# Row maxima copied once and placed by DMA, queries stored by key head, key loads moved behind a block's end

## The chip, the cores and the metric

The kernel runs on one core of one Trainium2 chip. The metric is the device time of one execution in microseconds, lower is better. Its engines are TensorE (PE), VectorE (DVE), ScalarE (ACT), GpSimd (POOL) and SyncE (SP); here SP issues every DMA. Each engine works through its own list of instructions in order and waits on semaphores for the others.

## The reference

A decoder layer in float32 for 2 sequences of 256 tokens, width 512. Three parts follow each other, each with a residual sum and a layer norm: a Mamba-2 block (128 heads of 64, 8 groups, chunks of 128), a cross attention and a mixture of three experts. The change lies in the cross attention:

```python
NUM_HEADS, NUM_KV_HEADS, HEAD_DIM = 32, 8, 16      # context: 2 x 512 tokens
q = (query @ Wq).reshape(b, sq, 32, 16);  k, v = (key @ Wk), (value @ Wv)   # 8 key heads
k = jnp.repeat(k, 4, axis=1);             v = jnp.repeat(v, 4, axis=1)
probs = softmax(einsum('bhqd,bhkd->bhqk', q, k) * 16 ** -0.5)
out = einsum('bhqk,bhkd->bhqd', probs, v).reshape(b, sq, 512) @ Wo
x = layernorm(x + out)
```

## The kernel before

`decoder_program` builds two blocks, one after the other: `ssm_block` (the Mamba-2 part and, at its end, keys and values of the cross attention from `EarlyInputs`) and `attention_ffn_block` (queries, attention, experts). A block ends when all five engines have reached its end.

**Scores in bfloat16.** Queries and keys are each split in three bfloat16 parts. A score is the sum of six products of a query part and a key part (`TERMS`); these are stacked along the contraction, six times 16 rows, so one matmul of 96 rows gives it (`ROWS` = 96). For that, `k_st` (three buffers, one per key head in a ring) holds six copies of 16 rows of key parts, and `q_st` six of query parts for the 4 query heads of that key head. Both are filled from DRAM (`k_parts_d`, `q_parts_d`): the splits are stored there and read back in the stacked order, six DMAs for each buffer.

**Row maxima.** The softmax subtracts each query row's maximum. `row_scores` computes scores with the queries on the partitions, DVE reduces them (`row_max`, negated), POOL splits the 16 columns of maxima in three bfloat16 parts (`split_max`), and PE (`max_rows`) turns them into 12 rows of the PSUM tile `odd_ps`: three rows for each of the 4 query heads. ACT (`max_row`) copies these 12 rows into `q_st` below the 96 rows, once for each of the 4 heads with a mask (`head_mask`) as scale, so that head h sees its own three rows and zeros elsewhere. `k_st` has ones there. `scores` contracts over 108 rows and so gives scores less their maximum; ACT takes the exponential (`exps`), and `values` multiplies with the values.

**Order per key head** (PE's `head(kv)`, steps n = 0 to 7): `values(kv, n)`, `scores(kv, n + 2)` (from n = 6 on those of kv + 1), `row_scores` of the next head or the next but one, which run 7 steps ahead (`AHEAD`), and at n = 3 `max_rows(kv + 1)`; then `turn_pv`. ACT copies the 4 masked rows of kv + 1 in two pairs, after the exponentials of steps 4 and 5.

**SP's order.** At the end of `ssm_block` it stores `k_parts`, waits for that store, issues `load_keys` for heads 0 to 2 (18 DMAs) and reaches the block's end. In the second block it loads three constants (`ident`, `ident_b`, `head_mask`), for which PE waits before its first transposes; then it stores query parts (tile 0, then tiles 1 to 3), loads `q_st` of heads 0 to 2, issues `wo`, nine small inputs and the two expert weights `w1`, `w2` (3 MB each), and then, for heads 3 to 7, waits until the scores of head kv - 3 are done and issues 6 key and 6 query loads.

**The query stage** ahead of the heads: 16 transposes of `x_acc` (line 1465), 4 groups of f32 products with `wq` (line 1475), and for each group a split by ACT and DVE (lines 1260, 1322, 1262, 1325), whose last step counts `part3_done`.

Of the kernel before, what the change touches and what calls it, by code (L numbers as in the profile page):

```python
# [6 lines left out]
ACT = mybir.ActivationFunctionType  # L7
AX = mybir.AxisListType
F32 = mybir.dt.float32
# [47 lines left out]
TERMS = ((0, 0), (0, 1), (1, 0), (1, 1), (0, 2), (2, 0))  # L57
# [13 lines left out]
class EarlyInputs:  # L71

    def __init__(self, nc, ctx):
# [10 lines left out]
        self.ctxT, self.wk, self.wv, self.wq = place(CT), place(KVW), place(KVW), place(D)  # L84
        self.k_parts = ctx.enter_context(nc.sbuf_tensor("k_parts", [P, 3, CT], BF16))
# [22 lines left out]
def ssm_block(nc, A, x_acc, early):  # L108
# [4 lines left out]
    with ExitStack() as ctx:  # L113
# [15 lines left out]
        ident = sb("ident", [P, P])  # L129
# [100 lines left out]
        def _(sp):  # L230
# [90 lines left out]
            for name, dst in (("wk", early.wk), ("ctxT", early.ctxT), ("wv", early.wv), ("wq", early.wq)):  # L321
                sp.dma_start(dst, A[name]).then_inc(early.loaded, 16)
# [544 lines left out]
        def _(pe):  # L867
# [173 lines left out]
            def keys(b):  # L1041
                pe.wait_ge(early.loaded, 4 * 16)
# [32 lines left out]
def attention_ffn_block(nc, A, x_acc, early):  # L1075


    q_parts_d = nc.dram_tensor("q_parts_d", [3, D, T], BF16).ap()

    with ExitStack() as ctx:  # L1080
# [14 lines left out]
        ident = sb("ident2", [P, P])  # L1095
        ctxT, wq = early.ctxT, early.wq
        v_tok, k_st, st_in = early.v_tok, early.k_st, early.st_in
        head_mask = sb("head_mask", [P, REP])
# [12 lines left out]
        ident_b = sb("ident_b2", [P, P], BF16)  # L1111
# [3 lines left out]
        q_st = [sb(f"q_st{i}", [P, REP, T], BF16) for i in range(RING)]  # L1115
        nmax = sb("nmax", [P, RING, TT, REP])
# [32 lines left out]
        const_in = sem("const_in")  # L1149
        wo_in = sem("wo_in"); w1_in = sem("w1_in"); w2_in = sem("w2_in"); small_in = sem("small_in")  # L1150
        q_out = sem("q_out"); out_done = sem("out_done2")
# [22 lines left out]
        def _(sp):  # L1174
            sp.dma_start(ident[:], A["ident"]).then_inc(const_in, 16)
            sp.dma_start(ident_b[:], A["ident_b"]).then_inc(const_in, 16)
            sp.dma_start(head_mask[:], A["head_mask"]).then_inc(const_in, 16)

            def load_queries(kv):
                s = kv % RING  # L1180
                for i, (qj, _) in enumerate(TERMS):
                    sp.dma_start(q_st[s][AD * i:AD * (i + 1)],
                                 q_parts_d[qj, kv * REP * AD:(kv + 1) * REP * AD].rearrange("(h d) t -> d h t", h=REP)
                                 ).then_inc(st_in[s], 16)

            for j, (first_tile, tiles) in enumerate(((0, 1), (1, KD))):
                sp.wait_ge(part3_done, tiles)
                for part in range(3):
                    sp.dma_start(q_parts_d[part, first_tile * P:tiles * P].rearrange("(k p) t -> p k t", p=P),
                                 q_parts[:, part, first_tile:tiles]).then_inc(q_out, 16)  # L1190
                sp.wait_ge(q_out, 3 * 16 * (j + 1))
                for kv in ((0, 1), (2,))[j]:
                    load_queries(kv)
# [8 lines left out]
            sp.dma_start(w2[:], A["w2"]).then_inc(w2_in, 16)  # L1202
            for kv in range(RING, KVH):
# [9 lines left out]
        def _(pool):  # L1213
            nc.gpsimd.memset(minus_half[:], -0.5).then_inc(halves_set, 1)
            pool.wait_ge(halves_set, 1)
            pool.wait_ge(early.v_done, 3)
# [36 lines left out]
        def _(act):  # L1253
# [23 lines left out]
            act.wait_ge(const_in, 3 * 16)  # L1277
# [449 lines left out]
```

## Time and profile before

| | us |
|---|---|
| median of 3 runs (lowest, highest) | 1090.53 (1087.94, 1092.82) |
| the profiled execution | 1088.29 |
| its span, first to last instruction | 1086.5 |
| busy: PE / DVE / ACT / POOL | 996.3 / 819.8 / 626.3 / 416.6 |
| DVE's 128 reductions of row maxima (line 1332) | 82.5 |
| mean granted TensorE clock | 0.97 of 2.4 GHz |

The Mamba-2 block fills the span to about 804 us, the query stage and the first maxima run to 849, the eight heads to 967, and output projection and experts to the end. The page's slices show PE at 90% or more nearly everywhere, with the exception of the slices around 800 to 840 us. The times of rows are counted from the first instruction of the profiled execution; "released by" is the last thing for which an idle engine waited.

### The profile page before, as it was taken

What the parts mean: (1) busy time and instruction counts of PE and PEld (TensorE: products, weight loads), DVE (VectorE), ACT (ScalarE), POOL (GpSimd) and SP (SyncE); (2) the same over time, 40 slices, a digit from 0 to 9 for tenths busy, and PEclk for the clock granted to TensorE, in tenths of its full rate; (3) what the DMA queues carried; (4) which work ended last, traced back from release to release, by engine and by line L of the source; (5) the groups of instructions that cost most, each with busy time, mean ns of one, the idle gap of its engine ahead of it and who ended that gap; (6) DMA issues with size and microseconds to landing.
All of it is one profiled execution on the core that took longest, in us unless ns stands there. A gap on an engine that the chain in (4) does not pass through costs nothing. (4 is left out here: it accounts for less than half of the span.)

```text
span 1086.5 us, 18803 instructions
## 1 busy us (share of the span) xinstructions
PE 996.3 (92%) x5746; PEld 706.6 (65%) x5746; DVE 819.8 (75%) x1336; ACT 626.3 (58%) x1076; POOL 416.6 (38%) x332
## 2 busy tenths in 40 slices
PE   5589999999999999999999999999947988889997
PEld 4467877878778787788878778788732222235443
DVE  6898888979989997998998889787616667624424
ACT  4587667576575767667676675774302577740210
POOL 1046546546554564564565465366500001000001
PEclk9899999999999999999999999999967799999999
DMA  5645434534444443444344335351014611000001
GB/s 179 212 142 157 165 114 138 168 123 143 160 120 135 158 146 130 149 133 153 120 160 164 122 129 177 123 213 49 1 54 153 279 31 37 23 1 1 0 1 39
DMA packets 46463, 127.68 MB, mean 118 GB/s; under 512 B 7520, under 2 KB 13280, under 8 KB 45792
## 3 DMA queue, kind: packets, MB, share of 16 engines
q1 hardware_dynamic: 46432, 127.29, 35.5%
q8 instruction: 17, 0.28, 0.1%
q14 instruction: 14, 0.11, 0.0%
HBM read 123.47 MB, written 3.80 MB: 117 GB/s over the span
## 5 line engine op out<-in xcount | busy, mean ns | idle before, releaser
L884 PE MATMUL proj_ps<-h_hi,w_hi 128*128 128x512 f32 x568 | 229.4, 404 | 0.6 <-DVE w_lo L644 0.6
L654 DVE SCALAR_TENSOR_TENSOR conv_acc<-proj_ps,conv_w,conv_acc 128x510 f32<-128x510 f32 (+2 forms) x237 | 176.8, 746 | 61.2 <-ACT conv_acc L429 37.6
L884 PE MATMUL proj_ps<-h_hi,w_lo 128*128 128x512 f32 x568 | 222.0, 391 | 0.0
L884 PE MATMUL proj_ps<-h_lo,w_hi 128*128 128x512 f32 x568 | 221.6, 390 | 0.0
L354 POOL TENSOR_TENSOR y_tmp<-y_tmp,gate 128x512 f32<-128x512 f32 x64 | 130.1, 2033 | 224.8 <-DVE y_tmp L693 224.8
L429 ACT ACTIVATE conv_acc<-proj_ps,conv_b,conv_w 128x512 f32<-128x512 f32 x79 | 61.2, 775 | 161.8 <-PE proj_ps L884 161.4
L644 DVE TENSOR_TENSOR w_lo<-w_raw,w_hi 128x512 fp32r<-128x512 f32 x144 | 136.7, 971 | 12.9 <-ACT w_hi L421 12.9
L884 PEld LDWEIGHTS proj_ps<-h_hi,w_lo 128*128 128x128 f32 x568 | 106.6, 188 | 23.7
L884 PEld LDWEIGHTS proj_ps<-h_hi,w_hi 128*128 128x128 f32 x568 | 106.7, 188 | 22.7 <-issue 1.2
L884 PEld LDWEIGHTS proj_ps<-h_lo,w_hi 128*128 128x128 f32 x568 | 107.0, 188 | 20.2
L1332 DVE TENSOR_REDUCE nmax<-max_ps 128x1 f32<-128x512 f32 x128 | 82.5, 686 | 31.7 <-PE max_ps L1486 30.3
L347 POOL TENSOR_TENSOR off_mat<-off_mat,cb_off 128x512 f32<-128x512 f32 x64 | 82.8, 1294 | 60.8 <-DVE cb_off L720 60.8
L366 POOL TENSOR_TENSOR sq_sum<-sq_sum,sq 128x512 f32<-128x512 f32 x56 | 79.2, 1414 | 64.2 <-ACT sq L474 64.2
L965 PE MATMUL out_ps<-wo_hi,y_hi 128*128 128x512 f32 x256 | 99.9, 390 | 0.0
L965 PE MATMUL out_ps<-wo_lo,y_hi 128*128 128x512 f32 x256 | 99.6, 389 | 0.0
L965 PE MATMUL out_ps<-wo_hi,y_lo 128*128 128x512 f32 x256 | 99.6, 389 | 0.0
L359 POOL TENSOR_TENSOR y_lo<-y_tmp,y_hi 128x512 fp32r<-128x512 f32 x64 | 86.7, 1354 | 22.5 <-ACT y_hi L469 22.5
L699 DVE SCALAR_TENSOR_TENSOR wo_lo<-wo_raw,gnorm,wo_hi 128x512 fp32r<-128x512 f32 x64 | 86.5, 1351 | 5.1 <-ACT wo_hi L462 5.1
L949 PE MATMUL y_ps<-m_mat,hc 128*64 128x128 f32 x1024 | 81.9, 281 | 8.1 <-DVE hcd L676 5.0
L421 ACT CAST w_hi<-w_raw 128x512 fp32r<-128x512 f32 x144 | 87.4, 609 | 1.5 <-PE proj_ps L884 1.5
L480 ACT ACTIVATE m_mat<-m_mat,acs_tok 128x128 f32<-128x128 f32 x256 | 80.2, 389 | 2.0 <-DMA m_mat<-acs_rows 2.0
L685 DVE TENSOR_TENSOR m_mat<-m_mat,cb 128x1024 f32<-128x1024 f32 x64 | 78.0, 1218 | 3.7 <-ACT m_mat L487 3.5
(249 smaller groups left out, 1612.8 us busy)
## 6 DMA issues: line engine op xcount, KB each, us to landing
w_raw<-in_w_main SPq DMA_DIRECT2D x72, 512.0 KB, 3.3
m_mat<-acs_rows SPq DMA_DIRECT2D x64, 512.0 KB, 5.1
wo_raw<-in_w_out SPq DMA_DIRECT2D x32, 512.0 KB, 3.3
off_mat<-exp_acs SPq DMA_DIRECT2D x64, 256.0 KB, 4.2
w<-in_w SPq DMA_DIRECT2D x2, 3072.0 KB, 16.9
q_st<-q_parts_d SPq DMA_DIRECT2D x48, 64.0 KB, 2.3
early_space<-in_ctxT SPq DMA_DIRECT2D x1, 2048.0 KB, 9.1
k_st<-k_parts_d SPq DMA_DIRECT2D x48, 32.0 KB, 1.8
```

The costliest lines, as they stand in the source:

```text
L347: nc.gpsimd.tensor_tensor(off_mat[:, u % 2], off_mat[:, u % 2], cb_off[:].unsqueeze(1).to_broadcast([P, 2, NB, P]), ALU.mult).then_inc(off ...
L354: nc.gpsimd.tensor_tensor(y_tmp[:, u % 2, :], y_tmp[:, u % 2, :], gate[:, u % 2, :], ALU.mult).then_inc(gated, 1)
L359: nc.gpsimd.tensor_tensor(y_lo[:, u % 2, :], y_tmp[:, u % 2, :], y_hi[:, u % 2, :].bitcast(F32), ALU.subtract).then_inc(y_lo_done, 1)
L421: nc.scalar.copy(w_hi[:, n % WR].rearrange("p k o -> p (k o)"), w_raw[:, j % WR, n % 2].rearrange("p k o -> p (k o)")).then_inc(w_hi_done, 1)
L480: ins = nc.scalar.activation(m_mat[:, 2 * u, cols], m_mat[:, 2 * u, cols], ACT.Abs, scale=-1.0, bias=acs_tok[:, c, bass.ds(g * HG + 2 * u, ...
L644: nc.vector.tensor_tensor(w_lo[:, n % WR].rearrange("p k o -> p (k o)"), w_raw[:, n // 2 % WR, n % 2].rearrange("p k o -> p (k o)"), w_hi[ ...
L654: ins = nc.vector.scalar_tensor_tensor(acc[:, :, k:], src[:, :, :SEQ - k], conv_w[:, col, KC - 1 - k], acc[:, :, k:], ALU.mult, ALU.add)
L699: nc.vector.scalar_tensor_tensor(wo_lo[:, u % 2, :], wo_raw[:, u // 2 % 2, u % 2, :], gnorm[:, bass.ds(g * U + u, 1)], wo_hi[:, u % 2, :]. ...
L884: ins = nc.tensor.matmul(ps[:], w[:, n % WR, k, :], h[:, k, :], start=k == 0 and i == 0, stop=k == KD - 1 and i == 2)
L949: nc.tensor.matmul(y_ps[rows, cols], hc[:, u % 2, c, rows], m_mat[:, 2 * u + hh, cols], start=True, stop=c % 2 == 0)
L965: ins = nc.tensor.matmul(out_ps[t][:], y[:, u % 2, t * P:(t + 1) * P], w[:, u % 2, :], start=u == 0 and i == 0, stop=u == U - 1 and i == 2)
L1332: nc.vector.tensor_reduce(nmax[:, s, t, 2 * m + i:2 * m + i + 1], max_ps[:, i, :], AX.X, ALU.max, negate=True).then_inc(smax_done, 1)
```

## The change

1. `ident` and `ident_b` are loaded in the first block (in `EarlyInputs`) and used by the second; `head_mask` is gone. PE's wait for constants at the second block's start is gone.
2. The wait for the store of `k_parts` and the key loads move behind the end of the first block: `load_keys(0)` stands first in the second block, `load_keys(1)` and `load_keys(2)` stand behind the query loads of heads 0 and 1.
3. The columns of `wq` are ordered by key head, then dimension, then query head. The queries of one key head are stored by 3 DMAs of 64 rows (24 stores in all, 6 before), and `TERMS` is reordered so that a `q_st` is loaded by 3 DMAs of 48, 32 and 16 rows (6 before).
4. ACT copies the 12 rows of maxima once, into `m_rows`, after the exponential of step 4. POOL sets the lower rows of `q_st` to zero at the start. SP's `load_maxima(kv)` waits for that copy and issues 4 DMAs of 3 rows by 1 KB, each into one head's columns of `q_st`. PE's `scores(kv, 0)` waits for these DMAs. `load_maxima(0)` and `load_maxima(1)` stand behind the issue of `w2`; the later ones behind the key and query loads of the next head.
5. PE's `max_rows(kv + 1)` moves from step 3 to step 2.

```diff
-TERMS = ((0, 0), (0, 1), (1, 0), (1, 1), (0, 2), (2, 0))
+TERMS = ((0, 0), (1, 0), (2, 0), (0, 1), (1, 1), (0, 2))
+Q_RUNS = ((0, 3), (3, 2), (5, 1))
...
             sp.dma_start(early.k_parts_d.rearrange("j p t -> p j t"), early.k_parts[:]).then_inc(early.k_out, 16)
-            sp.wait_ge(early.ones_set, RING)
-            sp.wait_ge(early.k_out, 16)
-            for kv in range(RING):
-                load_keys(sp, early, kv)
             sp.wait_ge(vec_step, V["ln"])
...
-            sp.dma_start(ident[:], A["ident"]).then_inc(const_in, 16)
-            sp.dma_start(ident_b[:], A["ident_b"]).then_inc(const_in, 16)
-            sp.dma_start(head_mask[:], A["head_mask"]).then_inc(const_in, 16)
+            sp.wait_ge(early.ones_set, RING)
+            sp.wait_ge(early.k_out, 16)
+            load_keys(sp, early, 0)
+            def store_queries(kv):
+                j, half = kv // 2, slice(kv % 2 * REP * AD, (kv % 2 + 1) * REP * AD)
+                for part in range(3):
+                    sp.dma_start(q_parts_d[kv, part].rearrange("d h t -> (d h) t"), q_parts[half, part, j]
+                                 ).then_inc(q_out[kv % 2], 16)
             def load_queries(kv):
                 s = kv % RING
-                for i, (qj, _) in enumerate(TERMS):
-                    sp.dma_start(q_st[s][AD * i:AD * (i + 1)],
-                                 q_parts_d[qj, kv * REP * AD:(kv + 1) * REP * AD].rearrange("(h d) t -> d h t", h=REP)
-                                 ).then_inc(st_in[s], 16)
...
+                for first, run in Q_RUNS:
+                    sp.dma_start(q_st[s][AD * first:AD * (first + run)],
+                                 q_parts_d[kv, 0:run].rearrange("j d h t -> (j d) h t")).then_inc(st_in[s], 16)
+            def load_maxima(kv):
+                s = kv % RING
+                sp.wait_ge(m_row_done, kv + 1)
+                for h in range(REP):
+                    rows = slice(ROWS + 3 * h, ROWS + 3 * h + 3)
+                    sp.dma_start(q_st[s][rows, h, :], m_rows[rows, :]).then_inc(max_in, 16)
+            sp.wait_ge(part3_done, 1)
+            store_queries(0)
+            store_queries(1)
+            sp.wait_ge(q_out[0], 3 * 16)
+            load_queries(0)
+            load_keys(sp, early, 1)
+            sp.wait_ge(q_out[1], 3 * 16)
+            load_queries(1)
+            load_keys(sp, early, 2)
+            sp.wait_ge(part3_done, 2)
+            store_queries(2)
+            store_queries(3)
+            sp.wait_ge(q_out[0], 2 * 3 * 16)
+            load_queries(2)
+            sp.wait_ge(part3_done, KD)
+            for kv in range(4, KVH):
+                store_queries(kv)
             sp.dma_start(wo[:], A["wo"]).then_inc(wo_in, 16)
...
             sp.dma_start(w2[:], A["w2"]).then_inc(w2_in, 16)
+            sp.wait_ge(zero_set, RING)
+            load_maxima(0)
+            load_maxima(1)
...
             for kv in range(RING, KVH):
                 sp.wait_ge(sc_ready, 8 * (kv - RING + 1))
                 load_keys(sp, early, kv)
                 load_queries(kv)
+                load_maxima(kv - 1)
+            load_maxima(KVH - 1)
...
+            for s in range(RING):
+                nc.gpsimd.memset(q_st[s][ROWS:P], 0.0).then_inc(zero_set, 1)
...
-            def max_row(kv, s, h):
+            def max_rows(kv):
                 act.wait_ge(mT_ready, kv + 1)
                 rows = slice(ROWS, ROWS + MROWS)
-                nc.scalar.activation(q_st[s][rows, h, :], odd_ps[rows, :], ACT.Copy, scale=head_mask[rows, h:h + 1]
-                                     ).then_inc(m_row_done, 1)
+                nc.scalar.copy(m_rows[rows, :], odd_ps[rows, :]).then_inc(m_row_done, 1)
...
                 for n in range(2, 8):
                     exps(kv, n)
-                    if n in (4, 5) and more:
-                        for h in (2 * n - 8, 2 * n - 7):
-                            max_row(kv + 1, (s + 1) % RING, h)
+                    if n == 4 and more:
+                        max_rows(kv + 1)
...
-            pe.wait_ge(const_in, 3 * 16)
             turn(x_acc, xT_ready, 4)
...
                 if n == 0:
-                    pe.wait_ge(m_row_done, REP * kv + REP)
+                    pe.wait_ge(max_in, REP * 16 * (kv + 1))
...
-                    if rest and n == 3:
+                    if rest and n == 2:
                         max_rows(kv + 1, s1)
```

## Rows read from the trace of the kernel before

**Rows 1.** SP's DMA issues in order of time: start, duration, what, count.
```profile
791.81 0.39 SPq L326 DMA_DIRECT2D k_parts_d<-k_parts  x1
795.50 8.21 SPq L104 DMA_DIRECT2D k_st<-k_parts_d  x18
...
819.48 5.49 SPq L1182 DMA_DIRECT2D q_st<-q_parts_d  x12
...
834.88 0.43 SPq L1194 DMA_DIRECT2D wo<-in_wo  x1
...
840.27 0.43 SPq L1202 DMA_DIRECT2D w<-in_w  x1
```

**Rows 2.** PE in order of time, with idle time before and its releaser.
```profile
806.76 1.97 PE L1465 MATMUL sc_ps<-ident,x_acc 128*128 128x128 f32 x8 [15.86 <-DMA head_mask<-in_head_mask]
...
843.82 1.91 PE L1507 MATMUL sc_ps<-q_st,k_st 108*128 108x512 bf16 x4
...
849.48 1.08 PE L1521 MATMUL pv_ps<-probs,v_kv 128*32 128x256 f32 x8
```

**Rows 3.** DVE, then ACT, in order of time.
```profile
816.09 0.69 DVE L1325 TENSOR_TENSOR q_parts<-probs,q_parts 128x512 bf16<-128x512 f32 x1 [0.68 <-ACT q_parts L1262]
...
840.20 2.40 ACT L1267 ACTIVATE q_st<-odd_ps,head_mask 12x512 bf16<-12x512 f32 x4 [12.25 <-PE odd_ps L1496]
...
902.20 1.02 ACT L1272 ACTIVATE probs<-sc_ps 128x1024 f32<-128x1024 f32 x1 [0.54 <-PE sc_ps L1507]
```

**Rows 4.** PE: `values` at steps 0 and 3 of head 3, step 0 of head 4.
```profile
897.89 0.64 PE L1521 MATMUL pv_ps<-probs,v_kv 128*32 128x256 f32 x8
...
902.53 0.64 PE L1521 MATMUL pv_ps<-probs,v_kv 128*32 128x256 f32 x8
...
912.83 0.64 PE L1521 MATMUL pv_ps<-probs,v_kv 128*32 128x256 f32 x8
```

**Rows 5.** PE's waits: total, times, longest; first of 860 to 941, then to 957 us.
```profile
PE pv_ps L1521 <- ACT probs L1272: 10.2, 12, 1.0
...
PE pv_ps L1521 <- ACT probs L1272: 12.8, 14, 1.4
PE max_ps L1486 <- DMA q_st<-q_parts_d: 0.9, 2, 0.7
```

**Rows 6.** POOL in order of time: memsets at the start, a split's first and last instructions.
```profile
0.78 2.73 POOL L337 MEMSET k_st<- 128x1024 bf16 x3
...
838.10 0.21 POOL L1228 CAST m_parts<-nmax 128x16 bf16<-128x16 f32 x1 [32.67 <-DVE nmax L1332]
...
901.82 0.21 POOL L1236 CAST m_parts<-m_rest 128x16 bf16<-128x16 f32 x1
```

**Rows 7.** Stretches: us, PE busy (count), granted clock, DMA share, GB/s.
```profile
792.00:794.00 2.00, 0.00 (x0) 0.90 0.65 247
...
810.00:812.00 2.00, 2.00 (x7) 0.84 0.00 0
853.00:855.00 2.00, 2.00 (x8) 0.50 1.06 451
855.00:857.00 2.00, 2.00 (x21) 0.99 0.98 418
...
968.00:970.00 2.00, 2.00 (x11) 0.50 0.00 0
```

**Rows 8.** Query stores of line 1189, from SBUF: issue to landing.
```profile
DMA to landing us min/median/max: 1.7/2.2/3.9
```

**Rows 9.** DMA issues of 780 to 870 us: what, KB each, us to landing.
```profile
wo<-in_wo SPq DMA_DIRECT2D x1, 1024.0 KB, 5.2
...
ident<-in_ident SPq DMA_DIRECT2D x1, 64.0 KB, 1.7
vision<-in_vision SPq DMA_DIRECT2D x1, 64.0 KB, 4.7
```

**Rows 10.** Expert weights w1 and w2: issue to landing.
```profile
DMA to landing us min/median/max: 13.3/16.9/20.5
```

More of the change, by code:

```diff
@@ L84, in __init__ @@
         self.ctxT, self.wk, self.wv, self.wq = place(CT), place(KVW), place(KVW), place(D)
+        self.ident = ctx.enter_context(nc.sbuf_tensor("ident", [P, P], F32))
+        self.ident_b = ctx.enter_context(nc.sbuf_tensor("ident_b", [P, P], BF16))
         self.k_parts = ctx.enter_context(nc.sbuf_tensor("k_parts", [P, 3, CT], BF16))
@@ L126, in ssm_block @@
         out_ps = [bank("out_ps%d" % t) for t in range(TT)]
-        ident = sb("ident", [P, P])
+        ident = early.ident
         causal = sb("causal", [P, P])
@@ L320, in _ @@
                     slot(Slot(s, g + 1, g))
-            for name, dst in (("wk", early.wk), ("ctxT", early.ctxT), ("wv", early.wv), ("wq", early.wq)):
+            for name, dst in (("wk", early.wk), ("ctxT", early.ctxT), ("wv", early.wv), ("wq", early.wq),
+                              ("ident_b", early.ident_b[:])):
                 sp.dma_start(dst, A[name]).then_inc(early.loaded, 16)
@@ L1041, in keys @@
             def keys(b):
-                pe.wait_ge(early.loaded, 4 * 16)
+                pe.wait_ge(early.loaded, 5 * 16)
                 if b == 0:
@@ L1093, in attention_ffn_block @@
                  sc_ps[1][:, 0, :], sc_ps[1][:, 1, :], pv_ps[:], odd_ps[:]]
-        ident = sb("ident2", [P, P])
+        ident, ident_b = early.ident, early.ident_b
         ctxT, wq = early.ctxT, early.wq
         v_tok, k_st, st_in = early.v_tok, early.k_st, early.st_in
-        head_mask = sb("head_mask", [P, REP])
         wo = sb("wo", [P, KD, D])
@@ L1110, in attention_ffn_block @@
         first = sb("first", [P, P])
-        ident_b = sb("ident_b2", [P, P], BF16)
         x1T = sb("x1T", [P, KD, T])
@@ L1115, in attention_ffn_block @@
         q_st = [sb(f"q_st{i}", [P, REP, T], BF16) for i in range(RING)]
+        m_rows = sb("m_rows", [P, T], BF16)
         nmax = sb("nmax", [P, RING, TT, REP])
@@ L1147, in attention_ffn_block @@
         sel_b = sb("sel_b", [P, NB, 2, NE])
-        const_in = sem("const_in")
         wo_in = sem("wo_in"); w1_in = sem("w1_in"); w2_in = sem("w2_in"); small_in = sem("small_in")
-        q_out = sem("q_out"); out_done = sem("out_done2")
+        q_out = [sem(f"q_out{i}") for i in range(2)]; max_in = sem("max_in"); zero_set = sem("zero_set"); out_done = sem("out_done2")
         xT_ready = sem("xT_ready"); xT_even = sem("xT_even"); xT_odd = sem("xT_odd")
@@ L1202, in _ @@
             sp.dma_start(w2[:], A["w2"]).then_inc(w2_in, 16)
+            sp.wait_ge(zero_set, RING)
+            load_maxima(0)
+            load_maxima(1)
+            for i in range(2):
+                sp.wait_ge(q_out[i], KVH // 2 * 3 * 16)
             for kv in range(RING, KVH):
@@ L1276, in _ @@
             nc.scalar.copy(lead[:, 5:6], minus_half[:, 0:1]).then_inc(pv_done, 1)
-            act.wait_ge(const_in, 3 * 16)
-            for h in range(REP):
-                max_row(0, 0, h)
+            max_rows(0)
             def head(kv, s, more=True):
@@ L1528, in turn_pv @@
                 pe.wait_ge(pv_done, kv + 1 + 1)
-                pe.wait_ge(m_row_done, REP * (min(kv + 2, KVH) if isinstance(kv, int) else kv + 2))
+                pe.wait_ge(m_row_done, min(kv + 2, KVH) if isinstance(kv, int) else kv + 2)
                 pe.wait_ge(attn_done, kv + 1)
@@ L1699 @@
     parts["wk"], parts["wv"] = rows_k(w["L0_xattn_Wk"]), rows_k(w["L0_xattn_Wv"])
-    parts["wq"], parts["wo"] = rows_k(w["L0_xattn_Wq"]), rows_k(w["L0_xattn_Wo"])
+    parts["wo"] = rows_k(w["L0_xattn_Wo"])
+    wq = w["L0_xattn_Wq"].reshape(D, KVH, REP, AD).transpose(0, 1, 3, 2).reshape(D, D)
+    parts["wq"] = rows_k(wq)
     parts["w1"] = w["L0_ffn_w1"].reshape(NE, KD, P, D).transpose(2, 0, 1, 3)
@@ L1710 @@
     parts["text"] = (token >= VIS).astype(np.float32)
-    parts["head_mask"] = np.zeros((P, REP), np.float32)
-    for h in range(REP):
-        parts["head_mask"][ROWS + 3 * h:ROWS + 3 * h + 3, h] = 1.0
     parts["every"] = np.ones((P, P), np.float32)
```

15 lines of the change are left out of this document (4 added, 11 removed).

## Prediction

> **What bounds the kernel now.** I read the page's slices first: PE is busy at 90% or more in nearly every slice, with one hole around 800 to 840 us. Then the chain of waits and the timelines, engine by engine, there. The change touches nothing in the Mamba-2 loops and nothing behind the attention, so only the stretch from 791 us to the end of head 7 (967 us) is in play. In it three things end last, one after the other.
>
> First, a hole at the block's end. SP issues the store of the key parts at 791.81 (over at 792.20), waits for its landing until 795.50 and then issues 18 key loads until 803.71 [rows 1]. All other engines are through by 792, yet the block ends behind SP, and PE's first transposes, at 806.76, are released by the load of `head_mask`, after 15.86 us without work [rows 2].
>
> Second, the query stage and the first maxima: the first part of the queries is split at 816.78 (816.09 + 0.69), ACT copies the four masked rows of head 0 from 840.20 [rows 3], `scores` start at 843.82 and the first `values` at 849.48 [rows 2].
>
> Third, the heads. Head 3 takes 912.83 - 897.89 = 14.94 us, and three of its steps 902.53 - 897.89 = 4.64 us, 1.55 each [rows 4]. Over all heads PE waits 12.8 us, in 14 waits, for exponentials, and 0.9 us for query loads [rows 5]. The 14 are two in each of heads 0 to 5 (10.2 us in 12 waits, 1.70 a head) and two in head 6 (the other 2.6) [rows 5]. They stand where ACT does two masked copies ahead of an exponential; one copy is 2.40 / 4 = 0.60 us [rows 3].
>
> **Part 1: the block's end.** Without the wait and the 18 issues SP reaches the end at 792.20 in place of 803.71: 11.5 us earlier [rows 1]. That a block's end doesn't wait for DMAs in flight shows in the same rows: the last key load was issued at 803.71 and the next block ran half a microsecond later. The constants no longer stand between the block's start (804.18) and PE: 2.6 us more. So the transposes start at 806.76 - 14.1 = 792.7. The 32-partition memsets of POOL cost at most the 0.91 us each of the 128-partition ones, doubled for twice the columns, so some 5.5 us in all, under the 32.67 us in which POOL idles ahead of the first split [rows 6]. The added `ident_b` load in the first block is one issue, hidden.
>
> The clock matters a little. It falls around 793.6 (0.90 over 792 to 794), with PE idle, and comes back at about 810.6 (0.84 over 810 to 812), after transposes and the first products [rows 7]. So the 3.9 us of PE work from 806.76 on ran at 1.2 GHz; with PE idle for 1.8 us in place of 15.86 it may keep 2.4 GHz, and saves from 0 to 1.9 us. Against it: among the later 16 transposes of the same kind PE is fully busy and the clock is at 0.50 all the same (968 to 970) [rows 7]. I take 0.5. The Trainium skill (TensorE: Matmul & The Clock Gate, Part 4: PE-mode transpose) says that transposes don't count as busy for the clock in the way that matmuls do; the row of 968 agrees. By that rule alone this gain would be nil, by full speed throughout it would be 1.9. So the first part of the queries is split at 816.8 - 14.6 = 802.2, and if nothing else stood in the way all up to the first `values` would come 14.6 us earlier.
>
> **Part 2: SP's list, and what stands in the way.** The maxima of head 0 now reach `q_st` by DMA, and `load_maxima(0)` stands behind the issue of `w2`. From 802.2 SP has to issue 57 DMAs up to `w2`: 24 query stores, 9 query loads, 12 key loads, 12 weights and small inputs. One issue takes 5.49 / 12 = 0.457 (query loads), 8.21 / 18 = 0.456 (key loads), or (840.70 - 834.88) / 12 = 0.485 (weights) [rows 1]. 57 at 0.465 are 26.5 us; two waits for stores to land add 1.1 (a store takes 2.2 in the middle [rows 8], of which three further issues cover 1.4). `w2` is issued by 829.8, 10.9 us earlier than before (840.70). Head 0's maxima are copied by 840.20 - 14.6 + 0.60 = 826.2, so they are ready before SP gets there.
>
> Now the DMA queue. `wo` (1 MB) was issued by 835.3 and landed 5.2 us later, at 840.5; `vision`, 64 KB, issued 0.47 us after it, took 4.7 us and landed at the same moment, where a load of the same size on an idle queue took 1.7 [rows 9]. So a small DMA waits for the bytes queued ahead of it. `w2` took 20.5 us to land [rows 10], 840.70 + 20.5 = 861.2, with the engines full (451 GB/s [rows 7]). With 10.9 us less it lands at 850.3, and the four DMAs of head 0's maxima, 3 KB each, with it or 0.3 us behind. The first `scores` then start at about 850.3 in place of 843.82: **6.5 us later**, where the head start alone would have made them 14.6 earlier. Bounds: issue at 0.43 or 0.485 each moves `w2` by -2.0 or +1.1; the clock's part by -1.4 or +0.5. So +3 to +8. The Trainium skill (DMA: Bandwidth & Descriptors, Queues, rings and completion order, and Why a DMA increments its semaphore by 16 and not by 1) says that each DMA engine takes its descriptors in ring order and that a DMA of 3 rows uses only 3 engines; the rows of `vision` agree with the first, no row here shows the second. By it the maxima wait only for what `w1` and `w2` put on those three, and could land up to a microsecond or two ahead of `w2`.
>
> From the first `scores` to the first `values` the order of work is as before (5.66 us [rows 2]), and so, I take it, is the clock, which stood at 0.50 until 855 and at 0.99 from there [rows 7].
>
> **Part 3: the heads.** ACT does one unmasked copy of about 0.6 us per head in place of four: 1.8 us less work, and none of it ahead of an exponential that PE waits for. An exponential is 1.02 us [rows 3] and a step 1.55, so the copy between those of steps 4 and 5 (0.5 us of slack) delays none. So the 14 waits go, 12.8 us. The 0.9 of query loads go in part: 9 issues stand in place of 12, 1.4 us less, but the row scores that need them come 0.7 us sooner; I keep 0.6 for that. DVE comes next, with 82.5 / 8 = 10.3 us of reductions for a head (the table above). PE is then the bound, 14.94 - 1.70 = 13.24 us for a head.
>
> What takes the place of ACT's copies: `max_rows` now runs at the end of step 2, 3 x 1.55 = 4.65 us after the head's start, which POOL's split allows (its last instruction ends at 902.03, 4.14 after the head's start [rows 4, 6]). ACT is free of the exponential of step 4 at 5.35, copies until 6.0, SP issues four DMAs by 6.0 + 4 x 0.46 = 7.85. The landing isn't in the trace for such a DMA (SBUF to SBUF, 3 rows): from below 1.7, the 64 KB load [rows 9] and the fastest store, from above 3.9, the slowest store [rows 8]. I take 1.7 to 2.2, since 3 KB are nearest to the smallest. Landed at 9.6 to 10.05; `scores(kv + 1, 0)` stands behind `values` of step 6, at 4.76 + 3 x 1.55 + 0.57 = 9.98. So heads 0 to 5 lose 0 to 0.1 each. Head 6 has no row scores behind step 0, its steps are 1.15, and the maxima come some 0.75 late, with 0.35 for the split: 1.1. SP is free in time: its key and query loads for the next head but one are issued within 4.1 us of the last `scores` of the head before. Sum: 12.8 + 0.9 - 0.6 - 1.1 = **12.0 us earlier**.
>
> **The sum.** 6.5 - 12.0 = -5.5 us against the profiled execution's own 1088.3, so 1082.8. The median of the runs shown, 1090.5, lies 2.2 above that execution and gives 1085.0. I forecast 1084.
>
> **Rivals.**
>
> *A, the forecast*, 0.55: with its bounds (+3 to +8, and -13 to -10 for the heads) 1078 to 1088.
>
> *B, the maxima overtake the weights*, 0.08: if small DMAs did not wait, head 0's maxima would land at 829.8 + 1.9 + 1.7 = 833.4, the first `scores` 10.4 us earlier, and the total would be -22.4: 1067. The row of `vision` speaks against it.
>
> *C, slower: the maxima are late in every head*, 0.16. One mechanism: copy, four issues, landing stand between `max_rows` and `scores(kv + 1, 0)`, and their slack is 2.1 us for the landing. Each microsecond above that costs 7 us over 7 heads. From a landing of 2.9 on the gain of 5.5 is gone; at 3.9 [rows 8] it is 1.8 x 7 = 12.6, and the time 1096. For it: stores from SBUF reach 3.9. Against it: the middle one is 2.2 with 64 KB or more.
>
> *D, the clock stays low longer*, 0.12: PE now idles some 20 us (829 to 850) ahead of head 0. At 1.2 GHz a step takes up to twice its 1.55 us, so four more slow steps cost some 5: 1089, no change.
>
> *E, the weights are through sooner* (SP's waits shorter, or only three engines' share counts), 0.09: first `scores` only 1 us later in place of 6.5: 1078, down to 1073.
>
> **How the numbers follow.** The range 1073 to 1094 takes in A, D, E and the nearer half of C; it leaves out B and the far half of C, 0.16. What can be told from no change is 0.5%, 5.4 us. A's middle lies just on that line (-5.5), so half of it counts as faster, most of the rest as no change. Faster: half of A 0.29, B 0.08, E 0.09, some 0.04 for smaller costs that I set too high: 0.50. No change: 0.33. Slower: C beyond its first microsecond and the tail of D, 0.17.
>
> **What would show it.** Right: first transposes at 792.7 us; `w2` issued near 830; PE idle from about 829 to 850, released by a DMA into `q_st`; first `scores` near 850; head 3 at 13.3 us with no wait for an exponential. Wrong: first `scores` near 833 (B); a wait for a DMA into `q_st` at step 6 of each head, above 0.3 us (C); a clock of 0.50 beyond some 862 (D). The forecast would also be wrong if the block's end waited for the key store in flight, which would take 3.3 us of the 14.1.

## The result and the profile after

The changed kernel takes 1084.24 us in the median of 9 runs (1081.18 to 1086.11), the kernel before 1090.53 (1087.42 to 1094.27, 9 runs): a ratio of 0.9939, interval 0.9925 to 0.9953. That is 0.6% faster, just outside what can be told from no change. The profiled execution is 1084.24 us with a span of 1082.2, against 1088.29 and 1086.5 before: the medians differ by 6.3 us, the two spans by 4.3. Two executions of the kernel before, of 1251.89 and 5530.15 us, which stood beside experiments 7, 10 and 11, were in a slower state and are left out of every ratio and median here.

The start times of the same work in both profiled executions show where time came and went:

| start of | before | after | difference | forecast |
|---|---|---|---|---|
| transposes of `x_acc` [rows 2] | 806.76 | 792.59 | -14.2 | -14.1 |
| first query part split (end) [rows 3] | 816.78 | 800.69 | -16.1 | -14.6 |
| `w2` issued (end) [rows 1] | 840.70 | 831.77 | -8.9 | -10.9 |
| first `scores` [rows 2] | 843.82 | 850.93 | **+7.1** | +6.5 |
| head 3 [rows 4] | 897.89 | 899.90 | +2.0 | |
| head 4 [rows 4] | 912.83 | 912.95 | +0.1 | |
| transposes after head 7 | 967.20 | 962.04 | -5.2 | -5.5 |
| first `wo` product | 971.34 | 965.37 | -6.0 | |
| end of the span | 1086.5 | 1082.2 | -4.3 | -5.5 |

SP's issues in order of time in the changed kernel (start, duration, what, count), against [rows 1]:

```profile
791.70 0.39 SPq L330 DMA_DIRECT2D k_parts_d<-k_parts  x1
795.39 2.65 SPq L107 DMA_DIRECT2D k_st<-k_parts_d  x6
800.73 3.72 SPq L1180 DMA_DIRECT2D q_parts_d<-q_parts  x6
...
818.24 7.66 SPq L1180 DMA_DIRECT2D q_parts_d<-q_parts  x12
825.94 0.58 SPq L1213 DMA_DIRECT2D wo<-in_wo  x1
...
831.34 0.43 SPq L1221 DMA_DIRECT2D w<-in_w  x1
831.89 2.92 SPq L1194 DMA_DIRECT2D q_st<-m_rows  x4
```

The maxima of head 0 are issued right behind `w2`. The end of the first split (800.00 + 0.69) is DVE's row, against [rows 3]:

```profile
800.00 0.69 DVE L1350 TENSOR_TENSOR q_parts<-probs,q_parts 128x512 bf16<-128x512 f32 x1 [0.68 <-ACT q_parts L1291]
```

PE in order of time, with idle time before and its releaser, against [rows 2] and [rows 4]:

```profile
792.59 1.06 PE L1490 MATMUL sc_ps<-ident,x_acc 128*128 128x128 f32 x8 [1.80 <-PEq L116]
...
850.93 1.86 PE L1531 MATMUL sc_ps<-q_st,k_st 108*128 108x512 bf16 x4 [23.25 <-issue]
...
856.54 1.08 PE L1545 MATMUL pv_ps<-probs,v_kv 128*32 128x256 f32 x8
...
899.90 0.64 PE L1545 MATMUL pv_ps<-probs,v_kv 128*32 128x256 f32 x8
...
912.95 0.64 PE L1545 MATMUL pv_ps<-probs,v_kv 128*32 128x256 f32 x8
...
948.47 0.61 PE L1531 MATMUL sc_ps<-q_st,k_st 108*128 108x512 bf16 x2 [0.88 <-DMA q_st<-m_rows]
```

The hole of 15.86 us at the block's end is 1.80 now, and a hole of 23.25 us stands ahead of the first `scores` in its place. The trace names "issue" as its releaser, which is time in which it shows no wait; ACT's copy was long done, as ACT's row shows (against [rows 3]):

```profile
823.79 0.58 ACT L1296 CAST m_rows<-odd_ps 12x512 bf16<-12x512 f32 x1 [11.93 <-PE odd_ps L1520]
```

What `scores` wait for besides it is the four DMAs. The landing times of these rows count from the start of the issue: `w2` took 19.2 us and so landed at 831.34 + 19.2 = 850.5, 0.4 us before `scores` start. It is the longest in the row of both weights (issue to landing, shortest, median, longest; against [rows 10]):

```profile
DMA to landing us min/median/max: 12.4/15.8/19.2
```

PE's waits from the first `scores` to the end of the heads (total, times, longest), against [rows 5]:

```profile
PE max_ps L1510 <- DMA q_st<-q_parts_d: 1.7, 2, 0.9
...
PE sc_ps L1531 <- DMA q_st<-m_rows: 0.9, 1, 0.9
...
PE pv_ps L1545 <- ACT probs L1300: 0.5, 1, 0.5
```

Before, PE waited 12.8 us in 14 places for exponentials up to 957 us. All 14 are gone; the one wait of 0.5 is in head 7, where the kernel before has it too. Head 3 takes 912.95 - 899.90 = 13.05 us in place of 14.94.

Stretches of the changed kernel (us; then busy time and count of PE, PEld, DVE, ACT and POOL; then granted clock, DMA share, GB/s), against [rows 7]:

```profile
810.00:812.00 2.00, 0.34 (x1) 0.10 (x1) 1.70 (x3) 1.84 (x4) 0.00 (x0) 1.00 0.78 215
812.00:814.00 2.00, 1.36 (x4) 0.29 (x3) 1.99 (x4) 0.00 (x0) 0.00 (x0) 0.89 0.21 66
...
828.00:850.00 22.00, 0.00 (x0) 0.00 (x0) 0.41 (x1) 0.00 (x0) 0.00 (x0) 0.50 0.91 377
860.00:862.00 2.00, 2.00 (x16) 0.59 (x12) 0.64 (x2) 0.54 (x1) 1.08 (x5) 0.66 0.00 0
...
962.00:964.00 2.00, 1.96 (x16) 1.73 (x16) 1.27 (x3) 0.00 (x0) 0.00 (x0) 1.00 0.00 0
...
984.00:988.00 4.00, 4.00 (x6) 1.70 (x7) 2.60 (x2) 0.24 (x1) 0.00 (x0) 0.57 0.01 2
```

For 22 us PE does nothing while the DMA engines are busy (a share of 0.91) with expert weights that are needed much later. The clock stays at full speed through the transposes and the products with `wq`, falls at about 813.6, is back by about 861 in the heads, and is at 0.57 over 984 to 988, in the experts, where before it was up. There the same 16 products take 8.80 us in the changed kernel and 7.11 in the kernel before:

```profile
983.96 8.80 PE L1641 MATMUL max_ps<-attn,w 128*128 128x512 f32 x16 [0.62 <-DVE attn L1422]
...
989.93 7.11 PE L1617 MATMUL max_ps<-attn,w 128*128 128x512 f32 x16 [0.62 <-DVE attn L1397]
```

These are the 1.7 us between the -6.0 at `wo` and the -4.3 at the end. The 0.8 us between -5.2 and -6.0 go the other way: the transposes after head 7, at 0.50 before (968 to 970 [rows 7]), ran at 1.00 (962 to 964).

### The profile page after: what moved, and what is told of

Read it like the earlier page. It is cut to its first block and busy times, and to the rows that moved or that the text cites. A ratio compares the mean times of both kernels' runs of the same rounds, so it can differ in the third digit from the quotient of the medians.

```text
span 1082.2 us, 18799 instructions
## 1 busy us (share of the span) xinstructions
PE 992.7 (92%) x5746; PEld 704.3 (65%) x5746; DVE 819.4 (76%) x1336; ACT 612.2 (57%) x1052; POOL 422.1 (39%) x335
## 5 line engine op out<-in xcount | busy, mean ns | idle before, releaser
L884 PEld LDWEIGHTS proj_ps<-h_hi,w_hi 128*128 128x128 f32 x568 | 106.7, 188 | 22.6 <-DVE h_lo L639 1.4
L1300 ACT ACTIVATE probs<-sc_ps 128x1024 f32<-128x1024 f32 x64 | 65.5, 1024 | 61.6 <-PE sc_ps L1531 60.4
```

Of the source, the lines that this page charges most:

```text
L884: ins = nc.tensor.matmul(ps[:], w[:, n % WR, k, :], h[:, k, :], start=k == 0 and i == 0, stop=k == KD - 1 and i == 2)
```

## The experiments

The theory, from the prediction: the head start of 14 to 16 us is lost because head 0's maxima stand in SP's queue behind 6 MB of `w1` and `w2`. Its rivals: the hold-up has another cause; one of the other parts (24 stores, loads in three runs) brings or costs the time; a small DMA could pass the weights from another queue; and the latency of the maxima costs something in every head (rival C). All kernels here compute the full output. Diffs are against the changed kernel unless said otherwise. Each time is a median beside the runs of the kernel before on the same chip: 1091.51 for experiments 1, 2, 5 and 6, 1091.52 for 3, 4, 8 and 9, 1090.79 for 7, 10 and 11.

### 1. Maxima between the two weights

```diff
             sp.dma_start(w1[:], A["w1"]).then_inc(w1_in, 16)
+            sp.wait_ge(zero_set, RING)
+            load_maxima(0)
             sp.dma_start(w2[:], A["w2"]).then_inc(w2_in, 16)
-            sp.wait_ge(zero_set, RING)
-            load_maxima(0)
             load_maxima(1)
```

> Only the place of head 0's four maxima DMAs is changed: between w1 and w2, so that 3 MB fewer are queued ahead of them. Theory: first scores when w1 has landed, 831.3 + 12.4 = 843.7, 7.2 us earlier than in the changed kernel, and the same 7.2 at the end: 1077. Rival (the number of issues or the full engines matter, and not the bytes ahead): first scores stay near 850, or move by the 0.5 us of one issue.

Measured: 1077.88 us, ratio 0.988 (0.9841 to 0.992). PE in order of time:

```profile
844.19 1.87 PE L1531 MATMUL sc_ps<-q_st,k_st 108*128 108x512 bf16 x4 [15.42 <-issue]
```

`w1` landed at 832.01 + 12.4 = 844.4. The first `scores` follow the weight that is ahead of the maxima, to within half a microsecond.

### 2. Maxima ahead of all weights

```diff
+            sp.wait_ge(zero_set, RING)
+            load_maxima(0)
             sp.dma_start(wo[:], A["wo"]).then_inc(wo_in, 16)
...
             sp.dma_start(w2[:], A["w2"]).then_inc(w2_in, 16)
-            sp.wait_ge(zero_set, RING)
-            load_maxima(0)
             load_maxima(1)
```

> The four DMAs of head 0's maxima stand ahead of wo and of the expert weights in SP's list; those of head 1 stay behind w2. Theory (bytes queued ahead hold up the maxima): they are issued from 826 on and land by 830, so the first scores start near 830 in place of 850.9; the hold-up moves to head 1, whose maxima lie behind w2, now landing at about 853.7, so the scores of head 1 start there in place of 867.2: 13.5 us less than the changed kernel, 1070.7. Rival (the first maxima DMAs are slow for a reason of their own, or the wait is for something other than w2): first scores stay near 850, time near 1084.

Measured: 1071.24 us, ratio 0.9813 (0.9774 to 0.9851). PE at the first `scores` of head 0 and of head 1:

```profile
830.29 1.86 PE L1531 MATMUL sc_ps<-q_st,k_st 108*128 108x512 bf16 x4 [2.54 <-issue]
...
856.30 1.03 PE L1531 MATMUL sc_ps<-q_st,k_st 108*128 108x512 bf16 x2 [7.80 <-DMA q_st<-m_rows]
```

20.6 us of the hold-up are gone, and part of them comes back one head later: head 1's maxima are still behind `w2`, which landed at 834.35 + 21.9 = 856.3. The heads end 11.5 us earlier than in the changed kernel (950.50 against 962.04). The hold-up is settled: it is the bytes ahead of the maxima.

### 3. The block's end alone

Against the kernel before: the constants loaded in the first block, the key loads in the second (heads 0 and 1 first, head 2 behind the query loads of heads 0 and 1), all else as it was.

```diff
-            sp.wait_ge(early.ones_set, RING)
-            sp.wait_ge(early.k_out, 16)
-            for kv in range(RING):
-                load_keys(sp, early, kv)
...
-            sp.dma_start(ident[:], A["ident"]).then_inc(const_in, 16)
-            sp.dma_start(ident_b[:], A["ident_b"]).then_inc(const_in, 16)
-            sp.dma_start(head_mask[:], A["head_mask"]).then_inc(const_in, 16)
+            sp.wait_ge(early.ones_set, RING)
+            sp.wait_ge(early.k_out, 16)
+            load_keys(sp, early, 0)
+            load_keys(sp, early, 1)
...
+                if j == 0:
+                    load_keys(sp, early, 2)
```

> The kernel before with the block's end alone changed: constants loaded early, key store's wait and key loads in the second block; ACT's masked copies, six query stores and six query loads a head as before. Theory: query stage 16 us earlier, first scores near 828, but the loads of head 3 lie behind w2 (landing near 848 to 850), as in the run with masked copies: 1078 to 1080. If the 24 query stores and the loads in three runs are worth something by themselves, the run with masked copies (1079.1) is faster than this one.

Measured: 1075.09 us, ratio 0.9869 (0.9834 to 0.9904). PE in order of time, transposes and first `scores`:

```profile
792.96 1.06 PE L1464 MATMUL sc_ps<-ident,x_acc 128*128 128x128 f32 x8 [1.83 <-PEq L116]
...
827.92 1.91 PE L1505 MATMUL sc_ps<-q_st,k_st 108*128 108x512 bf16 x4
```

The first `scores` are 15.9 us earlier than before, and the time falls by 16.4: this part alone brings over twice what the whole change brings, and more than was expected.

### 4. Maxima by DMA alone

Against the kernel before: one copy into `m_rows`, four DMAs, `max_rows` at step 2, `load_maxima` where the changed kernel has it.

```diff
             sp.dma_start(w2[:], A["w2"]).then_inc(w2_in, 16)
+            sp.wait_ge(zero_set, RING)
+            load_maxima(0)
+            load_maxima(1)
...
-                nc.scalar.activation(q_st[s][rows, h, :], odd_ps[rows, :], ACT.Copy, scale=head_mask[rows, h:h + 1]
-                                     ).then_inc(m_row_done, 1)
+                nc.scalar.copy(m_rows[rows, :], odd_ps[rows, :]).then_inc(m_row_done, 1)
```

> The kernel before with parts 4 and 5 alone: one copy, four maxima DMAs, max_rows at step 2; block end, constants and query stores as before. Theory: w2 is issued at 840.7 and lands at 861.2, so the first scores start there in place of 843.8, 17.4 us later; the heads give back 12.2: 5 us slower than before, 1095 to 1096. Rival (what the single copy saves in the heads outweighs it, or the hold-up is peculiar to the changed list): 1079 to 1086.

Measured: 1096.61 us, ratio 1.0059 (1.004 to 1.0079): slower. PE:

```profile
859.41 1.87 PE L1521 MATMUL sc_ps<-q_st,k_st 108*128 108x512 bf16 x4 [15.67 <-issue]
```

`w2` landed at 839.85 + 19.6 = 859.4. The hold-up is 859.41 - 843.82 = 15.6 us here, and the 12 of the heads don't pay for it.

### 5. The change without the maxima's DMAs

The changed kernel with parts 4 and 5 undone (masked copies again, `max_rows` at step 3).

```diff
-            sp.wait_ge(zero_set, RING)
-            load_maxima(0)
-            load_maxima(1)
...
-                    if n == 4 and more:
-                        max_rows(kv + 1)
+                    if n in (4, 5) and more:
+                        for h in (2 * n - 8, 2 * n - 7):
+                            max_row(kv + 1, (s + 1) % RING, h)
```

> The changed kernel with its parts 4 and 5 undone: ACT's four masked copies per head again, max_rows at step 3, no maxima DMAs. Theory: first scores at 823.8 + 2.4 = 826.3 (24.6 us earlier than in the changed kernel), and the heads lose the 12 us that the single copy had saved: 12 less in all, 1072. So the maxima by DMA cost more at head 0 than they save over the heads. Rival (SP's longer list or the query stage sets the end anyway): above 1080.

Measured: 1079.14 us, ratio 0.9895 (0.9853 to 0.9938). The first `scores` start at 826.73, as expected, but the time is 7 us above the expectation. PE in order of time, and stretches:

```profile
851.66 0.60 PE L1521 MATMUL sc_ps<-q_st,k_st 108*128 108x512 bf16 x2
854.98 1.03 PE L1500 MATMUL max_ps<-k_st,q_st 96*128 96x512 bf16 x2 [2.71 <-DMA q_st<-q_parts_d]
855.95 1.08 PE L1535 MATMUL pv_ps<-probs,v_kv 128*32 128x256 f32 x8
...
858.78 1.08 PE L1535 MATMUL pv_ps<-probs,v_kv 128*32 128x256 f32 x8
```

```profile
852.00:854.00 2.00, 0.27 (x2) 0.00 (x0) 0.27 (x1) 1.02 (x1) 1.07 (x5) 1.00 0.10 29
...
856.00:858.00 2.00, 2.00 (x12) 0.58 (x12) 0.91 (x2) 0.00 (x0) 0.00 (x0) 0.50 0.00 0
```

With the heads so early, the next thing behind `w2` (landed 830.79 + 22.6 = 853.4) is late: the query load of head 3. PE waits 2.71 us, and then the clock stands at 0.50, so that a step takes 858.78 - 855.95 = 2.83 us in place of 1.55. Together these are most of the 7 us: 2.71, and some 3 for the 6 us from 854.98 on that PE worked at 0.50. This kernel has experiment 3's block end and the 24 stores and three-run loads besides; it is 4.1 us above it, with intervals that overlap. So the 24 stores and the three-run loads (and the later place of head 1's key loads) bring nothing that shows; they put the issue of `w2` some 5 us later (831.2 against 826.0), and experiment 3's own wait for head 3's queries is 0.88 us.

### 6. The weights issued by ACT

```diff
-            sp.dma_start(w1[:], A["w1"]).then_inc(w1_in, 16)
-            sp.dma_start(w2[:], A["w2"]).then_inc(w2_in, 16)
...
             max_rows(0)
+            nc.scalar.dma_start(w1[:], A["w1"]).then_inc(w1_in, 16)
+            nc.scalar.dma_start(w2[:], A["w2"]).then_inc(w2_in, 16)
```

> w1 and w2 are issued by ACT, after its copy of head 0's maxima, in place of SP: another DMA queue on the same 16 engines. If it is the order within one queue that holds up the maxima, those of head 0 are issued from 830.8 on and land by 834 to 838, first scores there, the time 13 to 17 us under the changed kernel: 1067 to 1071. If it is that the engines are full, the first scores come when w2 has landed, near 845: 6 us less, 1078.

Measured: 1081.24 us, ratio 0.9902 (0.987 to 0.9934), which is neither expectation; first `scores` at 851.55. SP's issues, and DMA issues of 780 to 860 us (what, count, KB each, median us to landing):

```profile
831.93 0.45 SPq L1216 DMA_DIRECT2D gate_w<-in_gate_w  x1
832.42 5.46 SPq L1217 DMA_DIRECT2D gate_r<-in_gate_r  x1
837.92 4.47 SPq L1218 DMA_DIRECT2D gate_b<-in_gate_b  x1
842.43 1.80 SPq L1219 DMA_DIRECT2D b<-in_b  x1
844.35 2.92 SPq L1194 DMA_DIRECT2D q_st<-m_rows  x4
```

```profile
wo<-in_wo SPq DMA_DIRECT2D x1, 1024.0 KB, 18.5
...
b<-in_b SPq DMA_DIRECT2D x1, 768.0 KB, 8.4
...
vision<-in_vision SPq DMA_DIRECT2D x1, 64.0 KB, 17.6
```

SP's queue was held up though it had only `wo` and small inputs: `vision` took 17.6 us in place of 4.7 [rows 9], and three issue instructions that otherwise take 0.43 took 5.46, 4.47 and 1.80. The maxima weren't even issued until 844.35. By then `w2` was nearly through (landed 826.93 + 17.9 = 844.8), so here the first `scores` do not wait for `w2` itself, 6.7 us before them: ahead of the maxima in SP's own queue were `wo` (landed 847.3) and the load of `b2`, 768 KB (`b<-in_b`, landed 842.43 + 8.4 = 850.8). Why the issues stall isn't shown; this run says only that with 6 MB in the other queue the maxima come no sooner.

### 7. Only head 0's maxima issued by ACT

```diff
             sp.wait_ge(zero_set, RING)
-            load_maxima(0)
             load_maxima(1)
...
             max_rows(0)
+            act.wait_ge(m_row_done, 1)
+            act.wait_ge(zero_set, RING)
+            act.wait_ge(small_in, 9 * 16)
+            for h in range(REP):
+                rows = slice(ROWS + 3 * h, ROWS + 3 * h + 3)
+                nc.scalar.dma_start(q_st[0][rows, h, :], m_rows[rows, :]).then_inc(max_in, 16)
```

> The changed kernel, but the four DMAs of head 0's maxima are issued by ACT, on its own queue, once the nine small inputs have landed (near 834.5), while w1 and w2 lie in SP's queue. If only the order within SP's queue holds the maxima up, they land by 839 and the first scores start there, 12 us earlier: 1072. If a small DMA of another queue also waits until the engines have moved the 6 MB, as the run with the weights on ACT's queue suggests (wo took 18.5 us there), the first scores stay near 850: 1084.

Measured: 1081.47 us, ratio 0.9917 (0.9897 to 0.9937), an interval that overlaps the changed kernel's; the first `scores` lie between the two expectations. ACT's issues, then PE:

```profile
837.01 3.43 ACTq L1310 DMA_DIRECT2D q_st<-m_rows  x4
```

```profile
848.57 1.87 PE L1536 MATMUL sc_ps<-q_st,k_st 108*128 108x512 bf16 x4 [19.55 <-issue]
```

The four DMAs of 3 KB were alone in their queue and landed some 848.5 - 840.4 = 8.1 us after the end of the last issue, 3 ahead of `w2` (832.45 + 19.1 = 851.5). Behind each other in one queue they would have come with `w2`; with a free pass they would have taken 1 or 2 us. So order within the queue is a part of the hold-up (3 us of it), and another queue leaves the larger part; that this is the load on the DMA engines themselves is argued from the bytes in flight, not measured apart. The Trainium skill (DMA: Bandwidth & Descriptors, Queues, rings and completion order) says that each DMA engine takes turns between the queues that have work for it. This run agrees in so far as the small DMAs passed the tail of `w2`, but turns did not make them quick, and in experiment 6 the queue with 1 MB was not through before the one with 6 MB.

### 8. Twice as many maxima DMAs

```diff
-                    sp.dma_start(q_st[s][rows, h, :], m_rows[rows, :]).then_inc(max_in, 16)
+                    for b in range(NB):
+                        cols = slice(b * SEQ, (b + 1) * SEQ)
+                        sp.dma_start(q_st[s][rows, h, cols], m_rows[rows, cols]).then_inc(max_in, 16)
```

> The changed kernel with each maxima DMA cut into two halves of 512 bytes a row: eight issues per head in place of four. If the way from ACT's copy over SP's issues to the next scores has next to no slack (some 0.2 us in heads 0 to 5, none in head 6), four more issues of 0.69 us cost 2.5 us in each of seven heads: 17 to 18 us more, 1102. If the slack is larger than 2.7 us, or the maxima of the heads aren't on the path, no change: 1084.

Measured: 1112.04 us, ratio 1.019 (1.0165 to 1.0214). PE's waits, then two of its rows, then a stretch:

```profile
PE sc_ps L1533 <- DMA q_st<-m_rows: 18.7, 7, 3.9
```

```profile
870.59 1.03 PE L1533 MATMUL sc_ps<-q_st,k_st 108*128 108x512 bf16 x2 [2.41 <-DMA q_st<-m_rows]
...
873.41 1.03 PE L1533 MATMUL sc_ps<-q_st,k_st 108*128 108x512 bf16 x2
```

```profile
872.00:876.00 4.00, 4.00 (x18) 1.52 (x16) 2.38 (x4) 2.29 (x3) 0.40 (x1) 0.50 0.47 120
```

The waits are as expected, 18.7 us in 7 places, but the time rose by more: the ratio lies 0.025 above the changed kernel's 0.9939, hence (1.019 - 0.9939) x 1091.5 = 27 us. The other 8 or 9 us are the clock: behind each wait of some 2.4 us it stands at 0.50 and a step takes 2.82. The four more issues are 4 x 0.69 = 2.8 us, the waits 18.7 / 7 = 2.7 each: so the changed kernel has next to no slack left. Rival C's mechanism is real, and by these numbers one more issue per head would already cost (an estimate; no run has it).

### 9. The weights in six pieces between the heads' loads

Experiment 2, and `w1` and `w2` as six DMAs of 1 MB, one behind the query loads of each of heads 3 to 7 and one at the end.

```diff
+            def load_expert(i):
+                dst, name, sem_in = ((w1, "w1", w1_in), (w2, "w2", w2_in))[i // NE]
+                sp.dma_start(dst[:, i % NE], A[name][:, i % NE]).then_inc(sem_in, 16)
...
                 load_queries(kv)
+                load_expert(kv - RING)
                 load_maxima(kv - 1)
             load_maxima(KVH - 1)
+            load_expert(5)
```

> Head 0's maxima ahead of wo as in the run before, and the expert weights cut into six DMAs of 1 MB, one behind the query loads of each of heads 3 to 7 and one behind the last maxima, so that no maxima DMA has megabytes ahead of it. Theory: first scores near 830 (20.6 us earlier than in the changed kernel), no further hold-up in head 0 (the 7.8 us wait for head 1's maxima goes), heads as in the changed kernel: 1063 to 1065. Rival (the pieces hold up the maxima or the loads of their own head by their 2.4 us each): 12 us more, 1076.

Measured: 1064.87 us, ratio 0.977 (0.9751 to 0.979). PE's waits up to the end of the heads:

```profile
PE max_ps L1514 <- DMA q_st<-q_parts_d: 2.3, 5, 0.7
...
PE sc_ps L1535 <- DMA q_st<-m_rows: 0.9, 1, 0.9
```

The 7.80 us wait of experiment 2 is gone; a piece lands within 5.9 us, and the maxima behind it are in time. PE at the first `scores`, here and then in experiment 10:

```profile
829.83 1.86 PE L1535 MATMUL sc_ps<-q_st,k_st 108*128 108x512 bf16 x4 [2.34 <-issue]
...
827.89 1.91 PE L1543 MATMUL sc_ps<-q_st,k_st 108*128 108x512 bf16 x4
```

### 10. Masked copies for head 0 alone

Experiment 9, and ACT places head 0's maxima itself, since nothing waits for an exponential then.

```diff
-            max_rows(0)
+            act.wait_ge(zero_set, RING)
+            act.wait_ge(mT_ready, 1)
+            for h in range(REP):
+                rows = slice(ROWS, ROWS + MROWS)
+                nc.scalar.activation(q_st[0][rows, h, :], odd_ps[rows, :], ACT.Copy,
+                                     scale=early.head_mask[rows, h:h + 1]).then_inc(m_row_done, 1)
```

> The run with the weights in six pieces, and for head 0 alone ACT's four masked copies again (ACT has nothing else to do there). First scores at 823.5 + 2.4 + 0.1 = 826.0 in place of 829.8, SP's 24 query stores no longer ahead of them: 3.8 us less, 1061. Rival (PE's later start of head 0 was hidden by something else, the loads of head 3 or the clock): 1065.

Measured: 1062.26 us, ratio 0.974 (0.9727 to 0.9753), the best of all: 28 us below the kernel before and some 22 below the changed one. It is 2.6 us below experiment 9, where 3.8 had been expected, and the two intervals just touch. The first `scores` start at 827.89, 1.9 us ahead of experiment 9's 829.83 and 1.9 behind the expected 826.0.

### 11. Masked copies in all heads, weights in six pieces

Experiment 3 with the pieces of experiment 9.

```diff
-            sp.dma_start(w1[:], A["w1"]).then_inc(w1_in, 16)
-            sp.dma_start(w2[:], A["w2"]).then_inc(w2_in, 16)
...
                 load_queries(kv)
+                load_expert(kv - RING)
+            load_expert(5)
```

> The kernel with the block's end alone changed, and the weights in six pieces: ACT's masked copies in all heads, no maxima DMAs. It tells what the single copy with DMAs is worth when nothing is queued ahead: the heads keep their waits for exponentials, 1.7 us each, so 1073 to 1075, 9 to 10 us above the run with the weights in pieces and maxima by DMA (1064.9). If it came to within 3 us of that run, the maxima by DMA would be worth nothing.

Measured: 1071.53 us, ratio 0.9855 (0.982 to 0.989). PE's waits:

```profile
PE pv_ps L1523 <- ACT probs L1276: 13.2, 15, 1.4
```

The waits for exponentials are all there. Against experiment 9, with which the expectation compares it, it is 6.7 us above and not 9 to 10, but there head 0's maxima come by DMA too and `scores` start later (829.83). Against experiment 10, where head 0 has masked copies as here, it is 9.3 us above: about so much is the maxima's way by DMA worth in the other heads when nothing stands ahead of it. (The two also differ in the query stores and loads, whose share is not shown.)

## Why the prediction was right, and where it missed

The forecast was 1084 and the median is 1084.24; the likeliest case, A, is the one that happened. That the two agree to a quarter of a microsecond is luck: the forecast lies between two starting points (1082.8 and 1085.0), against its -5.5 the medians differ by 6.3 and the two spans by 4.3, and several of its terms missed, with opposite signs.

**The block's end** went as forecast: -14.2 against -14.1, with no wait for the store in flight. Experiment 3 shows it alone.

**The clock in the query stage** was worth more than I gave it. I gave it 0.5 us of a possible 1.9; the split came 16.1 - 14.2 = 1.9 us sooner. The clock stood at 1.00 up to 812, through the transposes, and fell only at about 813.6, behind a wait of 2.51 us in the row scores. The row of 968 to 970 [rows 7], on which I leaned, did not carry over: over 962 to 964 the same transposes after head 7 ran at 1.00 in the changed kernel. There the rule cited from the Trainium skill (TensorE: Matmul & The Clock Gate, Part 4: PE-mode transpose) forecast nil for this gain; the measured 1.9 speaks against using it as I did.

**SP's list** was costed too cheaply. The 24 stores take 7.66 / 12 = 0.64 each to issue in their longest row, not 0.465, so `w2` was issued 8.9 us earlier and not 10.9, in spite of the earlier split. Its landing of 19.2 instead of 20.5 made up for most of that, and the first `scores` came at 850.93 against the forecast 850.3. In this step I also read the rows wrongly: a landing counts from the start of the issue, and I added it to the issue's end. By the right reading my forecast of the landing was 849.9, and `w2` landed at 850.5.

**The maxima behind the weights**, +7.1 against +6.5, was the decisive step, and experiments 1, 2, 4 and 9 bear it out from both sides. Rival B (they overtake) fell. That the first `scores` start within 0.4 us of the landing of the weight ahead (850.93 against 850.5; 844.19 against 844.4 in experiment 1; 859.41 against 859.4 in experiment 4) leaves little of the one or two microseconds that the bound on three engines would have allowed.

**The heads** gave -12.3 against -12.0. The waits for exponentials went, but for the 0.5 that head 7 had and keeps. Query loads cost 1.7 us of waits, not 0.6: the landing of the loads is up to 3.7 us. Head 6 lost 0.88 to the last maxima and 0.4 to the split, 1.3 where I had 0.75 and 0.35. That the 0.88 came so near is two errors that cancel: four issues took 2.74 us (first row below, in the changed kernel) and not 1.85, while the landing took 948.47 - 947.36 = 1.1 us from the issue's end and not 1.7 to 2.2. The second error is the same misreading: the 1.7 of the rows counts from the issue's start, and so counted the landing was 948.47 - 946.7 = 1.8 us (second row, the last start). The waits alone give 12.8 - 0.8 - 1.3 = 10.7 us; the other 1.6 lie in shorter heads, 13.05 us for head 3 and not 13.24, for which no row here names a cause.

```profile
905.92 2.74 SPq L1194 DMA_DIRECT2D q_st<-m_rows  x4
...
L1194 SPq DMA_DIRECT2D q_st<-m_rows x32: 639/640/816, 831.9 to 946.7; - x32
```

(The second row is that of all 32 maxima DMAs: shortest, median and longest issue in ns, first and last start in us.)

Rival C did not come about, because of this short landing: copy until 6.0, issues until 6.0 + 4 x 0.69 = 8.8, landed at 9.9, against the 9.98 at which `scores` need them. Rival D (a low clock past 862) did not either: 0.66 over 860 to 862, then 1.00. What I had not seen is the 1.7 us that the clock took back in the experts, 984 to 988. PE's waits just ahead are the same in both kernels (1.50, 0.3 and 0.62 us), so what moved it there is not shown. Rival E needed the maxima by 844.8; they came at 850.9.

**A step that I left out**: each head start moves the other loads behind `w2` onto the path too. It costs next to nothing in the changed kernel, whose heads start only when `w2` has landed, and shows in experiments 2 (7.80) and 5 (2.71).

## What to carry to other kernels

A wait that a small transfer must end belongs ahead of bulk transfers in issue order, and bulk that is needed late goes out in pieces between the small ones: here that order was worth 19 us (experiment 9 against the changed kernel), three times the change itself. When several parts of a change are made at once, cost each alone: one part (-16 us by experiment 3) carried another that alone made the kernel slower. Where an engine's short waits are removed or added, price them with the clock behind them.

## What the runs showed of the hardware that I had not expected

- Waits of 2.4 to 3.9 us of PE in the heads had the clock at 0.50 behind them (experiments 5 and 8), and 18.7 us of them cost 27. The waits of up to 0.9 us in the changed kernel's heads had no such stretch behind them, nor had the 1.80 us hole ahead of the transposes. The length of one wait does not decide it: waits of 0.47, 0.71 and 0.81 us stand ahead of the transposes after head 7 in both kernels, and these ran at 0.50 before and at 1.00 in the changed kernel.
- A second issuing engine did not separate traffic: DMAs of 64 KB in SP's queue took 17 us beside 6 MB in ACT's, and SP's issue instructions themselves took up to 5.46 us in place of 0.43.
- An issue's cost depends on its shape: 0.43 us for loads of weights, 0.60 for a store of 64 rows and 0.64 for a DMA of 3 rows, as durations of single instructions. The landing of 3 rows within SBUF took 1.1 us from the end of the issue, 1.8 from its start, about what the 64 KB load of `ident` took on an idle queue (1.7 [rows 9]).
